# Marks of pairs of tiles taken ahead of tanh from the third block on

**Trace summary.** How to read it: one execution, slowest core, us unless ns; L and a number is a source line. 1 busy time by engine, 2 the same in 40 slices (tenths; PEclk the granted TensorE clock), 3 DMA queues, 4 the chain that set the end, 5 groups by cost and what they waited for, 6 DMA issues and landing times.

```text
span 925.1 us, 6388 instructions
## 1 busy us (share of the span) xinstructions
PE 915.4 (99%) x2474; PEld 434.9 (47%) x2474; DVE 849.0 (92%) x454; ACT 810.2 (88%) x334; POOL 186.9 (20%) x84
## 2 busy tenths in 40 slices
PE   8999999999999999999999999999999999999997
PEld 4554444444444444444444444444444444456545
DVE  6889999999999999999999899979999899997973
ACT  6989779989898999989899799987989889996981
POOL 0000000073000900046000640008300091001901
PEclk9999999999999999999999999999999999999999
DMA  9999978889887898878988789887988879887500
GB/s 344 411 424 427 371 301 341 332 303 338 311 320 286 307 335 319 293 278 332 331 300 322 279 315 333 315 289 284 340 322 304 322 273 337 316 301 281 196 23 25
DMA packets 40465, 281.73 MB, mean 305 GB/s; under 512 B 2928, under 2 KB 19568, under 8 KB 24816
## 3 DMA queue, kind: packets, MB, share of 16 engines
q1 hardware_dynamic: 31936, 276.77, 80.0%
q10 hardware_dynamic: 8496, 4.52, 1.7%
HBM read 277.09 MB, written 4.19 MB: 304 GB/s over the span
## 4 chain that ended last, share of the span: by engine, by line
PE 93%; DVE 4%; issue 1%; ACT 1%; DMA 1%; SPq 0%; POOL 0%; POOLq 0%; DVEq 0%
PE accT L819 79%; PE accT L828 10%; DVE pair_mark L566 1%; PE turned L862 1%; PE last_acc L828 1%; DVE ring L517 1%; DMA ring<-adj_tiles 1%; DVE ring L547 1%; DVE hid L512 1%; PE accT L789 0%; ACT ring L410 0%; ACT ring L414 0%; PE turned L789 0%; DVE marks L573 0%; PE turned L880 0%
## 5 line engine op out<-in xcount | busy, mean ns | idle before, releaser
L819 PE MATMUL accT<-ring,hid 128*128 128x512 f32 x1792 | 772.9, 592 | 2.4 <-ACT hid L373 1.3
L819 PEld LDWEIGHTS accT<-ring,hid 128*128 128x128 f32 x1792 | 338.9, 190 | 423.2 <-issue 418.3
L414 ACT ACTIVATE ring<-ring 128x4096 f32<-128x4096 f32 x122 | 437.6, 3615 | 4.7 <-DVE ring L517 2.1
L410 ACT ACTIVATE ring<-ring 128x4096 f32<-128x4096 f32 x84 | 303.3, 3611 | 75.3 <-DVE ring L547 72.5
L566 DVE SCALAR_TENSOR_TENSOR pair_mark<-ring 128x4096 bf16<-128x4096 f32 x60 | 265.2, 4420 | 26.9 <-issue 20.5
L517 DVE SCALAR_TENSOR_TENSOR ring<-ring 128x4096 f32<-128x4096 f32 (+2 forms) x58 | 187.0, 3243 | 7.3 <-DMA ring<-adj_tiles 6.8
L547 DVE TENSOR_SCALAR ring<-ring 128x4096 f32<-128x4096 f32 x84 | 189.5, 2285 | 2.8 <-DMA ring<-adj_tiles 2.8
L265 POOL TENSOR_TENSOR neg_mean<-moments,pool_const 128x8 f32<-128x8 f32 x7 | 15.1, 2157 | 692.3 <-DVE moments L607 692.3
L573 DVE TENSOR_TENSOR marks<-marks,pair_mark 128x4096 bf16<-128x4096 bf16 x60 | 137.5, 2292 | 2.0
L828 PE MATMUL accT<-ring,hid 128*128 128x512 f32 (+1 forms) x256 | 104.2, 540 | 0.0
L828 PEld LDWEIGHTS accT<-ring,hid 128*128 128x128 f32 x256 | 45.0, 191 | 35.5 <-issue 31.3
(11 more groups left out here) (64 smaller groups left out, 203.9 us busy)
## 6 DMA issues: line engine op xcount, KB each, us to landing
ring<-adj_tiles SPq DMA_DIRECT2D x122, 2048.0 KB, 7.8
ring<-adj_tiles SPq DMA_DIRECT2D x23, 512.0 KB, 13.7
x_sb<-x SPq DMA_DIRECT2D x8, 512.0 KB, 9.0
hid<-xT_tiles SPq DMA_DIRECT2D x15, 256.0 KB, 13.9
out<-norm_sb ACTq DMA_DIRECT2D x7, 512.0 KB, 8.6
ring<-adj_tiles SPq DMA_DIRECT2D x2, 256.0 KB, 3.8
hid<-xT_tiles ACTq DMA_DIRECT2D x1, 256.0 KB, 3.4
out<-norm_sb ACTq DMA_DIRECT2D x1, 256.0 KB, 2.3
```

Of the source, the lines that this page charges most:

```text
L410: nc.scalar.activation(ring[:, t % R, :, :], ring[:, t % R, :, :], ACT.Square).then_inc(act_squared, 1)
L414: nc.scalar.activation(ring[:, t % R, :, :], ring[:, t % R, :, :], ACT.Tanh).then_inc(filtered, 1)
L819: last = nc.tensor.matmul(accT[:, parity, a, :], hid[:, t, c * D:(c + 1) * D], ring[:, t % R, c, a * BANK:(a + 1) * BANK], start=(t == 0 a ...
```

**Starting point.**

| | before |
|---|---|
| median of 3 runs | 927.3 us |
| profiled execution | 926.89 us |
| its span | 925.1 us |
| TensorE busy | 915.4 us (99%) |
| VectorE busy | 849.0 us (92%) |
| ScalarE busy | 810.2 us (88%) |
| GpSimd busy | 186.9 us (20%) |
| DMA mean rate | 305 GB/s |
| one mark (L566), one add (L573) | 4.42 us, 2.29 us |
| clamp (L547), clamp and square (L517, whole tile) | 2.29 us, 4.42 us |
| ScalarE square (L410), tanh (L414) | 3.61 us, 3.62 us |
| ScalarE idle ahead of L410 for VectorE's clamp | 72.5 us in 18 waits |

**Computes.**

```python
sim = jnp.tanh(adj * simlar)                  # simlar is adj
filt = sim * (adj > 0).astype(sim.dtype)
vals, idx = jax.lax.top_k(filt, T)            # T = 350 of 8192 in each row
nnz = jnp.sum(filt != 0, axis=1)
keep = jnp.arange(T)[None, :] < nnz[:, None]
new_adj = jnp.zeros_like(filt).at[rows, idx].set(jnp.where(keep, vals, 0.0))
h2 = jnp.tanh(h @ W_proj + b_proj)
feat = jax.nn.relu(new_adj @ (h2 @ W_gcn) + b_gcn)
out = _layernorm(x + feat, axis=-1)
```

**Modification.**

`EARLY_MARKS` is 2. In blocks 2 to 7, VectorE takes the marks of a pair right behind the clamp of its second tile, from the clamped or squared values, and adds them at once; they wait for `squared`, not for `filtered` (tanh). ScalarE begins either tile of a pair only when `paired` counts the pair's marks. The load of a slot no longer waits for the marks where the tile before was of such a block. The marks of block 1's last pair are still taken at t = 1 of block 2, with the fold, ahead of block 2's first marks. The sums of later blocks are folded at the end of each odd block.

```diff
@@ -14,6 +14,8 @@
 GROUPS = IB // P
 SLOTS = 8
 FOLD_LAG = 2
+
+EARLY_MARKS = 2
 
 
 FIRST_DVE_SQUARES = (0, 1, 2, 5, 8, 11, 13)
@@ -283,7 +285,8 @@
                 if freed:
 
                     sp.wait_ge(bank_product, BANKS * (T - R + 1))
-                    sp.wait_ge(paired, T - R + 1)
+                    if T - R < EARLY_MARKS * NT:
+                        sp.wait_ge(paired, T - R + 1)
                 sp.dma_start(ring[:, s, :, :], adj_tiles[b, t]).then_inc(tile_loaded[s], 16)
 
             def load_x(source, groups):
@@ -404,7 +407,11 @@
                         hidden(between[c])
 
             def tanh_tile(b, t):
-                act.wait_ge(squared, b * NT + t + 1)
+                if b < EARLY_MARKS:
+                    act.wait_ge(squared, b * NT + t + 1)
+                else:
+
+                    act.wait_ge(paired, b * NT + t // 2 * 2 + 2)
                 squares = ACT_SQUARES if b > 0 else FIRST_ACT_SQUARES
                 if t in squares:
                     nc.scalar.activation(ring[:, t % R, :, :], ring[:, t % R, :, :],
@@ -558,7 +565,10 @@
                 tiles = ring[:, s - 1:s + 1, :, :].rearrange("p s (h c) i -> p s h (c i)", h=2)
                 sets = t == 1 and b % 2 == 0
                 target = marks if sets else pair_mark
-                dve.wait_ge(filtered, b * NT + t + 1)
+                if b < EARLY_MARKS:
+                    dve.wait_ge(filtered, b * NT + t + 1)
+                else:
+                    dve.wait_ge(squared, b * NT + t + 1)
                 if sets and b > 0:
                     dve.wait_ge(block_folded, b)
                 elif adds_before(b, t) > 0:
@@ -625,15 +635,18 @@
                         if t in FIRST_ADD:
                             add_pair(b, FIRST_ADD[t])
                         continue
-                    counting = t - FOLD_LAG
-                    if counting > 0 and counting % 2:
-                        mark_pair(b, counting)
-                        add_pair(b, counting)
-                    elif counting == -1:
+                    early = b >= EARLY_MARKS
+                    if t == 1 and b <= EARLY_MARKS:
                         mark_pair(b - 1, NT - 1)
                         add_pair(b - 1, NT - 1)
                         if b % 2 == 0:
                             fold_marks(b // 2 - 1)
+                    counting = t if early else t - FOLD_LAG
+                    if counting > 0 and counting % 2:
+                        mark_pair(b, counting)
+                        add_pair(b, counting)
+                    if early and b % 2 and t == NT - 1:
+                        fold_marks(b // 2)
                     if t == AT_ADD:
                         add_and_measure(b - 1, GROUPS, b)
 
@@ -641,9 +654,6 @@
             for b in range(NIB):
                 block_steps(b, b % 2)
             last_b = NIB - 1
-            mark_pair(last_b, NT - 1)
-            add_pair(last_b, NT - 1)
-            fold_marks(NIB // 2 - 1)
 
             def measure_piece(n):
                 k0, ks = PIECES[n]
```

**Predicted.** The prediction took TensorE to bound the kernel and added losses of 7.3 us at the third block's start and 4.9 us in the last block, 12.2 us over 927.3, to reach 939.5 us, range 934.5 to 943.

**After the run.** Slower: a run takes 1.8% more time than it did.

The kernel after took 943.69 us, the median of four runs (942.38 to 945.08); before, in the same session, 927.19 us (926.78 to 927.74). The ratio is 1.0177, 95% interval 1.0165 to 1.0189: 16.5 us slower. The four runs lie in two pairs, 944.87 and 945.08 at a mean granted clock of 0.990 and 0.988, and 942.51 and 942.38 at 0.993. The profiled execution is the one of 944.87 us, 17.98 us over the profiled one of before.

The account below looks back on a forecast made before the run.

Parts of the forecast that it names:

- TensorE bounds the kernel, so looser coupling of the other engines saves nothing in the middle: Middle blocks: the chain of waits lies on TensorE at 6.91 us a tile, so less dependence between VectorE and ScalarE saves nothing.
- The way to no loss that the forecast named: Both delays absorbed because VectorE, freed of waits for tanh and slots, runs far ahead: 927 us; within 0.2% given 4%.
- The third block starts late by about 7.3 us: Start of third block: TensorE wants tile 0 at 244.8, gets it at 252.2 after old and new marks; loses about 7.3 us.
- In the last block tile 15 comes 4.9 us late: Last block: second pass and mark behind the epilogue delay ScalarE to 900.7; TensorE wants tile 15 at 895.8; 4.9 us lost.
- one way to a longer time: Last block: VectorE reaching the epilogue late would make the time higher than forecast; no size of its own given.
- The sum of 12.2 us: Whole kernel: 7.3 us at the third block's start plus 4.9 us in the last block, over 927.3 us, giving 939.5 us.
- a lower granted clock: A 7 us pause of TensorE might lower its granted clock and make the time higher; no size of its own given.

**Why the prediction was right in its direction and too low in its size.**

The prediction named 939.5 us with a range up to 943; the measured 943.69 us lies above it.

**The main cause.** The change makes ScalarE wait for VectorE's marks, and in two places VectorE has something else ahead of these marks, where TensorE has too small a stock of finished tiles. At the start of the third block (block 2, counted from 0) it is what the old order left over: the marks and the add of block 1's last pair, 6.7 us, and the fold. In the last block it is the epilogue of the block before, with its wait for TensorE's projection. TensorE then stood idle for 7.17 us in the first place and for 4.80 us (1.35 and 3.45) in the second. In the profiled execution its granted clock fell to half in the 7.17 and in the 3.45 us and stayed there for some 6 us behind each, which cost another 2.88 and 2.85 us. With the marks and the add of block 1's last pair cut to one column and the epilogue put after tile 11's marks in the last block the kernel took 927.60 us against 927.31 before. (The cut shows the cause and is no repair: that pair is then missing from the counts.)

**TensorE bounds the kernel, so looser coupling of the other engines saves nothing in the middle.** Right. From the projection amid the third block to the one amid the last, 559.37 us passed after and 559.36 before. With both places cleared as above the ratio to before was 1.0006 (0.9996 to 1.0015): the early marks gain nothing even then. Freeing slots earlier did nothing visible either: with the loads waiting for the marks again the kernel took 942.95 us. The way to no loss that the forecast named, VectorE running far enough ahead, was closed in both places: it came to block 1's last pair at 235.30 us against 235.46 before, and in the last block it had to wait for the projection.

**The third block starts late by about 7.3 us, as block 1's last pair is marked, added and folded ahead of the new marks.** Right: 7.17 us, tile 0 handed over at 252.25 us where 252.2 was forecast. With only the marks and the add of that pair cut from 6.7 to 0.3 us, the wait fell to 0.91 us and the kernel took 934.59 us.

**In the last block tile 15 comes 4.9 us late.** Right: TensorE waited 1.35 us for tile 14 and another 3.45 for tile 15, 4.80 in all. The forecast put it down to both clamps and the mark standing behind the epilogue, which waits for the projection. With the epilogue put after tile 11's marks there, these waits vanished and the kernel took 937.13 us. VectorE did not come late to the epilogue, which the forecast had named as one way to a longer time: it waited 6.27 us there.

**The sum of 12.2 us.** Here it failed. The sum held the two waits alone. It named a lower granted clock as something that might make it more, and put it at nothing. It is a term of its own. In the profiled execution of after the 96 partial products (six tiles) behind the first pause took 44.35 us, against 41.47 us where the pause was filled with small products, and the 14 behind the second 8.49 us against 5.64: 5.73 us together, in a loss of 17.98. The waits, 11.97 us, were within 0.3 us of the forecast. In the median the loss was 16.5 us, so that some 4.5 us stand beside the waits. With the pauses filled the kernel took 939.96 us, 3.7 us less, with the granted clock at 1.00 and the waited-for tiles as late as before; that is close to the 939.5 that the waits alone had given, though 0.9 us of its 12.9 over before are not placed.

**How the term could have been seen.** The windows of before show the clock lower in idle time. While TensorE was fed, the granted clock stood at 1.00; in the last 4 us, where it had nothing more to do, it read 0.55 (columns: window and its length; busy us and instructions of PE, PEld, DVE, ACT, POOL; granted clock, DMA share, GB/s):

```profile
915.00:918.00 3.00, 3.00 (x29) 3.00 (x29) 2.35 (x10) 0.00 (x0) 0.26 (x1) 1.00 0.00 0
...
921.00:925.00 4.00, 0.00 (x0) 0.00 (x0) 0.72 (x3) 0.00 (x0) 0.09 (x1) 0.55 0.28 76
```

That was a warning that a wait of 7.3 us in mid-kernel might not come at its own length only. What the low level would cost behind the wait, no row of before shows.

**What to carry to other kernels.**

- Making one engine wait for another moves nothing on average if both have slack; look for the moments at which the awaited engine has something else first: leftovers of the old order at the seam to the new one, and a step that itself waits for the bottleneck. Here 6.7 us of old marks and one epilogue made the whole loss, with four blocks in between that lost nothing, though ScalarE waited 9.5 us for marks in each of them.
- Where the bottleneck takes work in smaller pieces near the end (3.4 us a tile instead of 6.9), the same delay that is hidden elsewhere shows.
- A pause of TensorE has two prices: its length, and the products behind it at the low clock, here 12.0 and up to 5.7 us. Give the second a number in the sum, and a range that spans the case in which it is small.
- Where such a pause can't be removed, products that do nothing can keep the clock up through it: here 30 of them ahead of the first wait and 4 and 13 ahead of the two others took 3.7 us back, and the useful products began no later for it than the tiles allowed.

**What the runs showed of the hardware.**

The low clock's cost behind a pause of one and the same length varies between executions. Against products at full clock (41.47 us for the 96 partial products behind the first pause, 5.64 for the 14 behind the second):

| profiled execution of | behind the pause at the third block | behind the pause in the last |
|---|---|---|
| the kernel after | 7.17 us idle, 2.88 us lost | 3.45 us idle, 2.85 us lost |
| the epilogue after tile 11's marks in the last block | 7.17 us idle, 2.67 us lost | no pause |
| block 7's marks behind tanh, as before | 7.33 us idle, 1.98 us lost | no pause |
| the loads waiting for the marks again | 7.27 us idle, 1.42 us lost | 3.45 us idle, 1.69 us lost |
| the marks of block 1's last pair cut to a column | 0.91 us idle, nothing lost | 3.45 us idle, 1.69 us lost |
| the marks of the last pairs of blocks 0 and 1 cut to a column | no pause | 3.46 us idle, nothing lost |

So a pause of 3.5 us may cost nothing or 2.9 us more, and this is the likely reason why the runs of the kernel after lie in two pairs 2.5 us apart; there is a trace of only one of them, so this is not shown. The clock can also fall after the pause: with the marks of block 1's last pair cut to a column it still read 1.00 from 898.2 to 901.6 us, while TensorE stood idle, then 0.79 to 903.0 and 0.50 to 905.0, with the products running again. The Trainium skill, "TensorE: Matmul & The Clock Gate", section "What's actually happening", says that how many products run at the low clock differs between runs of one kernel. It says so of a kernel's start; the table shows it for a pause in the middle.
